# MLP and folded attention layer: plain float32 products in place of three products of rounded parts

### What does this kernel compute?

```
# layer 0, the MLP behind the causal attention; w1 is 256x1024, w2 is 1024x256
hdn = _ln(_ln(x, g2, be2), gf, bf) @ w1 + b1
hdn = jax.nn.gelu(hdn, approximate=False)
x = x + (hdn @ w2 + b2)

# layer 3, 16 heads of 64; folded: (wq @ k') and (v @ wo) are made once from the context,
# so that scores = x @ fold (256 x 16*77) and the layer's output = probs @ vw (16*77 x 256)
```

### What was edited?

Every operand that was held as two float32r parts is held as one float32 tile, and each product of three matmuls is one matmul. The operations that made the parts are gone: the four on the MLP weights (`split`), the second Gelu or copy and the subtraction for each eviction. The weights are loaded to their place directly. In the folded layer ScalarE evicts nearly all banks alone, VectorE one of the two transposes of x in each half. The costs that the planner assumes are lowered.

```diff
@@ feed_forward
-def products(pe, out, pairs):
-    terms = [(left[:, i], right[:, j]) for left, right in pairs for i, j in PARTS]
-    for n, (left, right) in enumerate(terms):
-        ins = pe.matmul(out, left, right, start=n == 0, stop=n == len(terms) - 1)
-    return ins
...
-                products(pe, bk[:, 0:WIDTH[n]], [(w1[:, :, k, f * P:(f + 1) * P], split_of(("turn", n, k)))
-                                                 for k in range(ND)]).then_inc(own_banks.ready, 1)
+                for k in range(ND):
+                    ins = pe.matmul(bk[:, 0:WIDTH[n]], w1[:, k, f * P:(f + 1) * P], target_of(("turn", n, k)),
+                                    start=k == 0, stop=k == ND - 1)
+                ins.then_inc(own_banks.ready, 1)
...
-                    for a_, b_ in PARTS:
-                        ins = pe.matmul(bk[0:ROWS[i], 0:D], hT[:, a_, f, AT[i]:AT[i] + ROWS[i]], w2[:, b_, f, :],
-                                        start=f == 0 and (a_, b_) == PARTS[0], stop=f == nf - 1 and (a_, b_) == PARTS[-1])
+                    ins = pe.matmul(bk[0:ROWS[i], 0:D], hT[:, f, AT[i]:AT[i] + ROWS[i]], w2[:, f, :],
+                                    start=f == 0, stop=f == nf - 1)
...
-                act.activation(parts[:, 0], raw[:], ACT.Copy).then_inc(rounded, 1)
...
-                dve.tensor_tensor(dst[:, 1], full[:, at % NCUTS, 0:WIDTH[n]], dst[:, 0].bitcast(F32),
-                                  ALU.subtract).then_inc(lows.sem, 1)
...
-    main = spread(main, tag(1, [("split", k) for k in range(4)]), second // 2, second)
...
-COSTS = {"up": 0.8, "down": 2.3, "qk": 0.7, "flip": 0.4, "vals": 0.5, "ring": 0.3, "shift": 0.1, "row": 0.1, "turn": 0.3, "mix": 0.4,
+COSTS = {"up": 0.55, "down": 1.75, "qk": 0.7, "flip": 0.4, "vals": 0.5, "ring": 0.3, "shift": 0.1, "row": 0.1, "turn": 0.3, "mix": 0.4,
@@ plan_folded
-            plan.fill((FOLDED, "fold", kk, pp), 0.5, split(0.4, 0.5), one("pool", "kbd"))
+            plan.fill((FOLDED, "fold", kk, pp), 0.5, [("act", 0.5)], one("pool", "kbd"))
...
-                plan.add("pe", (FOLDED, "scores", i, m), 1.5, pair_free, *(one("dve", "turn", half, k) for k in range(ND)),
-                         *(one("dve", "fold", kk, pp) for pp in (2 * m, 2 * m + 1) for kk in range(ND)))
+                plan.add("pe", (FOLDED, "scores", i, m), 1.1, pair_free, one("dve", "turn", half, 0), one("act", "turn", half, 1),
+                         *(one("act", "fold", kk, pp) for pp in (2 * m, 2 * m + 1) for kk in range(ND)))
...
-                plan.add("pool", token, 1.1, ("act", token))
-                turned.append(token)
...
-            plan.add("pe", (FOLDED, "out", i, 1), 2.2, one("pe", "out", i, 0), *cut[1:])
+            plan.add("pe", (FOLDED, "out", i, 1), 1.5, one("pe", "out", i, 0), *(one("act", "turned", i, j) for j in (1, 2)))
@@ folded_layer
-                pool.tensor_tensor(dst[:, 1], full[:, full_of(token), 0:wd], dst[:, 0].bitcast(F32),
-                                   ALU.subtract).then_inc(lows.sem, 1)
...
-                    ins = products(pe, scores_of(token)[:, j], [(xT[:, :, k, i * P:(i + 1) * P],
-                                                                 fold[:, k, :, c0:c0 + UW // 2]) for k in range(ND)])
+                    for k in range(ND):
+                        ins = pe.matmul(scores_of(token)[:, j], xT[:, k, i * P:(i + 1) * P], fold[:, k, c0:c0 + UW // 2],
+                                        start=k == 0, stop=k == ND - 1)
...
-                    for term in PARTS:
-                        ins = pe.matmul(out_of(i), pT[:, i % 2, term[0], c, :], vw[:, term[1], c, :],
-                                        start=c == 0 and term == PARTS[0], stop=c == NPC - 1 and term == PARTS[-1])
+                    ins = pe.matmul(out_of(i), pT[:, i % 2, c, :], vw[:, c, :], start=c == 0, stop=c == NPC - 1)
...
+            act.activation(dst, bk[:, 0:wd], ACT.Copy, scale=factor).then_inc(ring.done["s"], 1)
```

More of the change, by code:

```diff
@@ L25 @@
 BF16 = mybir.dt.bfloat16
-F32R = mybir.dt.float32r
 I32 = mybir.dt.int32
@@ L71 @@
 HALF = BANK // 2
-PARTS = ((0, 0), (0, 1), (1, 0))
 Step = namedtuple("Step", "func shots gives masks")
@@ L343, in __call__ @@
     def __call__(self, name, shape, dt=F32):
-        size = math.prod(shape[1:]) * {F32: 4, F32R: 4, BF16: 2, U8: 1}[dt]
+        size = math.prod(shape[1:]) * {F32: 4, BF16: 2, U8: 1}[dt]
         tile = self.nc.alloc_sbuf_tensor_at(name, list(shape), dt, offset=self.at)
@@ L381 @@
               (WINDOWED, "row", 0, 0, 1): 3, (WEIGHTED, "att", 0): 2, (FOLDED, "scores", 0, 0): 6, (FOLDED, "scores", 2, 0): 6})
-DIRECT = ((1, 0), (1, 1), (1, 2), (3, 0), (3, 1), (3, 2))
 def emptied_by(token):
@@ L396, in emptied_by @@
     if layer == FOLDED:
-        if what == "turned":
-            return "v" if (args[0], args[1]) in DIRECT else "s"
-        return {"next": "s", "turn": "v", "fold": "v", "vw": "v"}.get(what)
+        if what == "turn":
+            return "vs"[args[1]]
+        return {"next": "s", "fold": "s", "vw": "s", "turned": "s"}.get(what)
     if (layer, what) == (WINDOWED, "vals"):
@@ L1103, in feed_forward @@
     nf = FF // P
-    w1, w2, raw1, raw2, g2, be2, b2, gf, bf, b1 = (t[n] for n in ("w1", "w2", "raw1", "raw2", "g2", "be2", "b2", "gf", "bf", "b1"))
-    xh, xnT, full, hT, st, mv, sd = (t[n] for n in ("xh", "xnT", "full", "hT", "st", "mv", "sd"))
-    loaded, rounded = sem("loaded"), sem("rounded")
+    w1, w2, g2, be2, b2, gf, bf, b1 = (t[n] for n in ("w1", "w2", "g2", "be2", "b2", "gf", "bf", "b1"))
+    xh, xnT, hT, st, mv, sd = (t[n] for n in ("xh", "xnT", "hT", "st", "mv", "sd"))
+    loaded = sem("loaded")
     of = lambda *what: [tok for tok in order if tok[0] in what]
@@ L1113, in feed_forward, with target_of @@
     closed = Tally(sem("closed"), [one for one in first_norms if one[0:2] in QUICK])
[L1114 to L1117, removed]
     nload = 3
-    weights = ((w1, raw1), (w2, raw2))
-    def split_of(token):
+    def target_of(token):
         what, n, k = token
-        return (xnT if what == "turn" else hT)[:, :, k, SPAN[n][0]:SPAN[n][1]]
+        return (xnT if what == "turn" else hT)[:, k, SPAN[n][0]:SPAN[n][1]]
     def sync(sp):
@@ L1133, in step @@
                     sp.wait_ge(*wait)
-                load_weight(sp, raw1, a["L0_xattn_w1"], loaded)
-                load_weight(sp, raw2, a["L0_xattn_w2"], loaded)
+                load_weight(sp, w1, a["L0_xattn_w1"], loaded)
+                load_weight(sp, w2, a["L0_xattn_w2"], loaded)
                 load_row(sp, t["rows"], a["L0_rows"], loaded)
@@ L1142, in step @@
             what, *args = token
[L1143 to L1148, removed]
+            if what == "root":
                 n, time = args
@@ L1191, in step @@
                 if (n, f) == (0, 0):
-                    pe.wait_ge(rounded, 4)
+                    pe.wait_ge(loaded, 16 * nload)
                 if f == 0:
-                    pe.wait_ge(*lows.after(("turn", n, ND - 1)))
-                products(pe, bk[:, 0:WIDTH[n]], [(w1[:, :, k, f * P:(f + 1) * P], split_of(("turn", n, k)))
-                                                 for k in range(ND)]).then_inc(own_banks.ready, 1)
+                    pe.wait_ge(*ring.emptied(("turn", n, ND - 1)))
+                for k in range(ND):
+                    ins = pe.matmul(bk[:, 0:WIDTH[n]], w1[:, k, f * P:(f + 1) * P], target_of(("turn", n, k)),
+                                    start=k == 0, stop=k == ND - 1)
+                ins.then_inc(own_banks.ready, 1)
             elif what == "down":
@@ L1203, in step @@
                     if i == CHUNKS[n][0]:
-                        pe.wait_ge(*lows.after(("up", n, f)))
-                    for a_, b_ in PARTS:
-                        ins = pe.matmul(bk[0:ROWS[i], 0:D], hT[:, a_, f, AT[i]:AT[i] + ROWS[i]], w2[:, b_, f, :],
-                                        start=f == 0 and (a_, b_) == PARTS[0], stop=f == nf - 1 and (a_, b_) == PARTS[-1])
+                        pe.wait_ge(*own_banks.emptied(("up", n, f)))
+                    ins = pe.matmul(bk[0:ROWS[i], 0:D], hT[:, f, AT[i]:AT[i] + ROWS[i]], w2[:, f, :],
+                                    start=f == 0, stop=f == nf - 1)
                 ins.then_inc(own_banks.ready, 1)
@@ L1214, in step @@
             what, *args = token
[L1215 to L1220, removed]
-                act.activation(parts[:, 0], raw[:], ACT.Copy).then_inc(rounded, 1)
-            elif what in ("turn", "up"):
+            if what in ("turn", "up"):
                 n, k = args
                 place = ring if what == "turn" else own_banks
-                at = cuts.index(token)
-                if at == 0:
+                if (what, n, k) == ("turn", 0, 0):
                     act.wait_ge(loaded, 16 * nload)
@@ L1229, in step @@
                 bk = place.bank(token)
[L1230 to L1233, removed]
-                       .then_inc(emptied["s"], 1)
[L1235 to L1242, removed]
```

(97 more changed lines are left out.)

### What does the profiler show before the change?

How to read it: one execution, slowest core, us unless ns; L and a number is a source line. 1 busy time by engine, 2 the same in 40 slices (tenths; PEclk the granted TensorE clock), 3 DMA queues, 4 the chain that set the end, 5 groups by cost and what they waited for, 6 DMA issues and landing times.

```text
span 379.6 us, 7550 instructions; the slowest of 8 cores (376.4 to 379.6 us)
## 1 busy us (share of the span) xinstructions
PE 345.7 (91%) x2811; PEld 234.0 (62%) x2811; DVE 251.0 (66%) x601; ACT 195.8 (52%) x340; POOL 121.3 (32%) x192
## 2 busy tenths in 40 slices
PE   5997889989989999889999989989979999989995
PEld 1555334434444444339897865767746878878994
DVE  4557988979988998108475765654127684497841
ACT  1365045636775656877254569635525444344460
POOL 4144001010644162221412475528604200223550
PEclk9999999999999999999999999989999999999999
DMA  7359998850000000000005998941770000000000
GB/s 226 90 107 122 128 128 100 266 194 3 0 2 2 2 0 3 3 2 2 2 0 68 105 115 126 221 154 27 241 262 0 2 1 3 2 0 0 2 29 29
DMA packets 16458, 26.26 MB, mean 69 GB/s; under 512 B 2650, under 2 KB 11802, under 8 KB 15650
## 3 DMA queue, kind: packets, MB, share of 16 engines
q1 hardware_dynamic: 16246, 25.76, 35.4%
q10 hardware_dynamic: 176, 0.02, 0.0%
HBM read 16.49 MB, written 0.53 MB: 45 GB/s over the span
## 4 chain that ended last, share of the span: by engine, by line
PE 70%; DVE 13%; ACT 7%; issue 4%; DMA 4%; POOL 1%; ACTq 0%; POOLq 0%; DVEq 0%
PE banks L800 10%; PE banks L776 8%; PE banks L740 7%; PE banks L245 7%; DVE nmx_causal L1040 5%; PE banks L713 5%; PE banks L1206 4%; PE banks L282 4%; PE banks L738 3%; PE banks L730 3%; PE banks L1870 2%; PE banks L2173 2%; PE banks L825 2%; DMA qs_window<-nmT_window 2%; DMA qs_window<-parts_window 2%
## 5 line engine op out<-in xcount | busy, mean ns | idle before, releaser
L1040 DVE TENSOR_REDUCE nmx_causal<-banks 64x1 f32<-64x512 f32 (+5 forms) x176 | 88.5, 549 | 10.4 <-PE banks L740 8.6
L924 ACT ACTIVATE probs_causal<-banks 128x640 f32<-128x640 f32 (+3 forms) x84 | 64.8, 798 | 37.8 <-PE banks L776 24.0
L740 PE MATMUL banks<-ks_causal,qs_causal 96*64 96x512 bf16 (+5 forms) x176 | 56.1, 334 | 2.7 <-DVE nmx_causal L1040 1.5
L776 PE MATMUL banks<-qs_causal,ks_causal 97*128 97x256 bf16 (+4 forms) x256 | 41.1, 270 | 2.9 <-ACT probs_causal L924 2.9
L800 PE MATMUL banks<-probs_causal,v_causal 128*17 128x256 f32 (+4 forms) x512 | 39.0, 377 | 1.4 <-ACT oT_causal L935 1.2
L647 POOL TENSOR_SCALAR_AFFINE_SELECT probs_causal<-probs_causal 128x512 f32<-128x512 f32 (+3 forms) x24 | 13.2, 551 | 80.0 <-ACT probs_causal L924 79.9
L776 PEld LDWEIGHTS banks<-qs_causal,ks_causal 97*128 97x128 bf16 (+1 forms) x256 | 22.4, 100 | 12.9 <-ACT probs_causal L924 6.1
L740 PEld LDWEIGHTS banks<-ks_causal,qs_causal 96*128 96x128 bf16 (+1 forms) x176 | 17.3, 99 | 20.1 <-DVE nmx_causal L1040 9.8
L647 POOL TENSOR_SCALAR_AFFINE_SELECT probs_window<-probs_window 128x512 f32<-128x512 f32 (+1 forms) x40 | 21.6, 547 | 19.5 <-ACT probs_window L924 17.8
L1040 DVE TENSOR_REDUCE nmx_window<-banks 128x2 f32<-128x384 f32 x32 | 17.3, 557 | 10.4 <-PE banks L740 10.2
L282 PE MATMUL banks<-identb 128*128 128x512 bf16 x59 | 16.9, 435 | 4.9 <-POOL near L600 4.4
(11 more groups left out here) (259 smaller groups left out, 721.0 us busy)
## 6 DMA issues: line engine op xcount, KB each, us to landing
ks_causal<-parts_causal SPq DMA_DIRECT2D x24, 137.6 KB
fs_weighted<-in_fside SPq DMA_DIRECT2D x4, 616.0 KB, 6.2
raw_ff<-in_L_xattn_w SPq DMA_DIRECT2D x2, 1024.0 KB, 6.0
qs_causal<-parts_causal SPq DMA_DIRECT2D x24, 72.0 KB
qs_window<-parts_window SPq DMA_DIRECT2D x24, 64.0 KB, 4.5
ks_window<-parts_window SPq DMA_DIRECT2D x12, 99.2 KB
xk_causal<-in_x_keys SPq DMA_DIRECT2D x2, 512.0 KB, 5.6
wk_folded<-in_L_xattn_wk SPq DMA_DIRECT2D x1, 1024.0 KB, 6.4
```

What stands on the lines that cost most here:

```text
L740: ins = pe.matmul(bk[0:rows, c:c + m], qs[q][0:KR, h, query:query + rows], ks[q][0:KR, h, key:key + m], start=cover is None, stop=True, sk ...
L776: ins = pe.matmul(banks[0:nk, at + side, o:o + n], ks[q][0:kr, 2 * pair + side, key:key + nk], qs[q][0:kr, 2 * pair + side, q0:q0 + n], st ...
L924: ins = act.activation(dst, src, ACT.Exp, scale=DH ** -0.5)
L1040: dve.tensor_reduce(dst, src, AX.X, ALU.max, negate=True).then_inc(ring.done["v"], 1)
```

### What were the times without the change?

| | |
|---|---|
| time, median of 2 runs | 385.07 us (382.73 to 387.41) |
| the profiled execution's own time | 381.26 us |
| its span on the slowest core | 379.6 us |
| PE busy | 345.7 us, 91% of the span, 2811 matmuls |
| DVE busy | 251.0 us, 66% |
| ACT busy | 195.8 us, 52% |
| POOL busy | 121.3 us, 32% |
| share of the chain that ended last | PE 70%, DVE 13%, ACT 7% |

### What did the forecast say?

The prediction took TensorE to bound the MLP and the folded layer, with VectorE close behind in the latter. Savings of 8.7 us in the MLP and 9 in the folded layer made about 18 us: 367 us, range 360 to 375.

### Did it help?

Run time went up by 1.6%.

| | before | after |
|---|---|---|
| median of all executions | 387.42 us (10) | 400.28 us (12) |
| ratio to the kernel before | | 1.0157, 95% interval 1.011 to 1.0205 |
| profiled execution, its own time | 381.26 us | 389.37 us |
| its span on the slowest core | 379.6 us | 387.6 us |
| matmul records on that core | 2811 | 2667 |

The account below looks back on a forecast made before the run.

Parts of the forecast that it names:

- TensorE sets the pace in both stretches: MLP and folded layer: TensorE bounds both; in the folded layer VectorE is close behind, 10.80 us against 11.92 in 12 us.
- The plain product of 256 columns takes 1.94 us for eight, 0.243 us each: Price read at L825: one plain product at 0.243 us replaces three float32r ones at 3 x 0.120 = 0.36 us.
- 8.7 us saved in the MLP's products and 12.5 in the folded ones: MLP: up products save 2.1 and 1.9 us, five down tiles 4.7; folded layer: scores save 6.5, output products 6.0.
- Of 13.7 us in the folded layer 9 count: Folded layer: savings of 6.5, 6.0 and 1.25 us count only as 9, since VectorE's reductions and the dependent steps remain.
- The large roundings of the weights lie beside the causal attention and count nothing: Four large roundings of the MLP weights, beside the causal attention: removing them was counted as no saving.
- GpSimd's part ahead of the last output products goes: Folded layer: the part made on GpSimd before the last output products, 1.25 us on the chain, disappears.
- VectorE loses its subtractions: Folded layer: VectorE drops its subtractions but keeps its reductions; no separate size given.
- The way to the other side that was named: Folded layer keeps its time through VectorE and dependent steps, MLP gives 6 us: about 379 us; within 2% had 0.11.
- A slower kernel: Whole kernel: the outcome of a slower time after the change, given a chance of 0.01.

### Why was the prediction wrong?

The main cause: a plain float32 product costs more TensorE time than the three float32r products that it replaces. A down tile of eight products of 256 columns took 3.45 us after the change and 2.88 us before, 0.431 us against 0.360 a product; over all the products that were changed, TensorE was busy 70.7 us against 60.1. With the rest of the change kept and three float32r products of one rounded tile in the place of each plain one, a core at full clock took 370.2 us, against 383.4 with the plain ones and 377.6 before the change. The Trainium skill, FP8 and Floating Point Precision, section TensorE Precision Notes, says that true float32 makes 4 passes through the array. An estimate from that page, with one pass taken for each float32r matmul, is 4 passes in place of 3, a ratio of 1.33. The measured one is 0.431 / 0.360 = 1.20: this case's trace agrees in side, and the measurement gives the size.

Point by point:

- TensorE sets the pace in both stretches: right in the MLP, where TensorE was busy 5.30 us longer and the stage grew by 4.60 (29.03 to 33.63 us). In the folded layer it was only in part right: with three float32r products in the place of each plain one, the weighted and the folded layer together took 115.1 us against 118.7 before, so about 3.6 us had been waits, for VectorE and GpSimd above all.
- The plain product of 256 columns takes 1.94 us for eight, 0.243 us each, and so less than the 0.36 us of three float32r ones: this is the step that failed. The row was that of the windowed layer's output, `x8`, and eight records are not eight products. That line's loop issues 4 matmuls a tile, 16 in all, and the trace of the kernel before has x32:

```profile
L825 PE MATMUL banks<-wout_window,mixedT_window x32: 379/379/483, 260.7 to 285.7; 128*128 128x256 f32 x32
```

  With four products in the 1.94 us, one is 0.485 us, dearer than the three; back to back in the down tiles it took 0.431. The count in the code beside the count in the row would have shown it before any run.
- 8.7 us saved in the MLP's products and 12.5 in the folded ones: wrong in sign by that step alone. At the chain's rates they cost 5.6 and 5.9 us more. With two float32r products in place of each plain one, which has the price that was assumed (0.24 us for 256 columns), the kernel took 362.3 us, 5 us below the forecast of 367 and inside its range. So the price alone turned the outcome.
- Of 13.7 us in the folded layer 9 count, as VectorE and the dependent steps hold the rest: too low. In that kernel with the assumed price the weighted and the folded layer together fell by 11.7 us, from 118.7 to 107.0.
- The large roundings of the weights lie beside the causal attention and count nothing: wrong in size. They were two of 1.9 us on ScalarE and two of 4.5 us on GpSimd, between 94 and 117 us, while the causal attention was under way. With the MLP's part of the change alone the first up product began 2.1 us earlier. The two chains are level until 107.67 us. In the kernel before, ScalarE then has the second rounding in its list ahead of an exponential that the chain runs through, and later two evictions of the transposed input of the MLP where one is left without the parts. Start us, us, one core at full clock, the first line from the list of ScalarE's instructions and the others from the chain:

```profile
108.92 1.91 ACT L1221 ACTIVATE w_ff<-raw_ff 128x2048 fp32r<-128x2048 f32 x1 [1.67 <-DVE nmx_causal L1040]
...
109.50 1.23 issue
110.73 0.42 ACT probs_causal L924
...
156.84 0.07 ACT full_ff L1239
156.91 0.45 issue
157.36 0.46 ACT xnT_ff L1239
```

  Behind the rounding the kernel with the MLP's part alone is 1.0 us ahead, ahead of the evictions 1.3, and behind them 2.1. So one rounding on ScalarE cost 1.0 us and the double evictions 0.8, which the prediction didn't count either; the roundings on GpSimd are not on the chain.
- GpSimd's part ahead of the last output products goes, and VectorE loses its subtractions: right. In the kernel before, the chain of the last tile ran through VectorE and GpSimd, start us, us, what, on core 2:

```profile
360.61 0.80 DVE tot_folded L2316
...
361.72 1.22 POOL pr_folded L2131
362.94 1.25 POOL pT_folded L2136
...
364.32 1.29 PE banks L2173 x9
365.62 1.40 PE banks L2198 x12
367.02 2.47 PE banks L2173 x21
```

  In the changed kernel the chain of that stretch is nearly all TensorE:

```profile
365.32 0.66 PE banks L2118 x6
365.97 3.02 PE banks L2094 x14
...
375.19 4.46 PE banks L2094 x20
```

  What that and the moved evictions were worth together is the 3.6 us by which the weighted and the folded layer together were shorter with three float32r products of one tile in place of those of two parts. The changed kernel spends it, and 2.5 us more, on dearer products: 121.2 us.
- The way to the other side that was named, VectorE and the dependent steps keeping their time, was not what happened. The rival that should have stood there was the price itself. A slower kernel had been given a chance of 0.01.

The sum as measured on one core at full clock, 377.6 us before and 383.4 after:

| stretch | change, us | of which |
|---|---|---|
| before the first up product | -2.75 | 1.0 for a rounding on ScalarE and 0.8 for the double evictions of the MLP's input; 0.64 in the first 12 us, which differ by 0.9 among the cores read |
| MLP | +4.60 | TensorE busy 5.30 longer |
| windowed layer | +1.46 | 0.58 for the fifth down tile; 1.04 for a transfer that was waited for before too, 7.17 us in place of 6.13 |
| weighted and folded layer | +2.49 | products +6.1 (121.19 us against 115.09 with three float32r ones), waits that are gone -3.6 |

The changes add up to 5.8 us. Of the first row 0.3 us have no cause named here, and of the MLP the 0.7 us by which it grew less than TensorE's busy time. What makes the transfer longer is not settled.

### What carries over to other kernels?

Before a duration is taken from a row, set its count beside the number of matmuls that the code issues there: a plain float32 matmul left two records here, and its price was 0.431 us for 256 columns against 0.120 us for one float32r matmul. So three float32r products of rounded parts were cheaper on TensorE than one plain product. The plain form can pay only where making the parts on the other engines costs more than that. Here it did not in either place: with the MLP alone changed, cores at full clock took 3.6 us more, and with the folded layer alone 2.9 us more. It is worth trying to keep the cheap products and drop only some of the work around them. Three products of one rounded tile in place of those of two parts ran 7.3 us faster than before, but that kernel only measures time: it leaves the second parts out, and its products are three times too large.

### What did the runs show of the hardware that was not expected?

- A plain float32 matmul appeared as two matmul records and two weight loads. Each record of 256 columns stands for 3.45 / 16 = 0.216 us on the chain, against 0.120 us for a float32r one, which is one record.
- Both kinds are printed as f32 in the operand's form. Two float32r matmuls and one plain one left the same number of records with the same form; only the mean duration (287 ns against 381 in the down product) and the busy time (8.6 us against 14.6) tell them apart.
- A weight load on TensorE took about the same for both kinds, 188 to 192 ns on the mean at 128 columns, and lay beside the products. In the MLP stage the loads were busy 26.64 of 29.03 us before and 25.54 of 33.63 after. Whether they hold the float32r products back, at 0.120 us each, no run here shows.
